# A recurrence with a mixture of experts behind it: projection just in time, and experts only for the tokens that chose them

## The edit

Units of 64 steps (128 tokens) replace the blocks of 128. The projection of a unit is computed during the unit before it and stays on chip. The shared expert of the unit before runs for its 128 tokens between the steps. For each token DVE, PE and POOL work out its two experts and its place in each expert's list, and write token number and gate to lists in DRAM. From unit 5 on, each unit works off two tiles: DVE picks the expert with most waiting tokens, POOL fetches the list's next 128 entries, the rows of x and the output's rows by indirect DMA, PE computes that expert for these rows, and POOL writes the output rows back. Behind the last step follow the last unit's shared expert and 16 tiles for what is left. That is 72 tiles of 128 rows in all, where before 16 blocks of 256 tokens went through 8 experts each.

```diff
-    TB = P
-    NB = T // TB
+    U = P // B
+    NU = T // U
+    SLOTS = [2 if n >= NE else 0 for n in range(NU)]          # NE = 5
+    TILES = 2 * (NU - NE) + 2 + FLUSH
...
-    xts = nc.dram_tensor("x_channels", [NB, P, KC * N], f32).ap()
-    xws = nc.dram_tensor("xw_channels", [P, G, LEAD + T + 2], f32).ap()
+    xrows = nc.dram_tensor("x1_rows_all", [NTOK, C], f32).ap()
+    lists = nc.dram_tensor("expert_lists", [E * REG, 2], i32).ap()
...
+                put(tiles, ("T", 0), KC, 0.15)                 # plan of a unit: piece, matmuls, us of one
+                put(has_s, "ROWS", KC, 0.15, 2)
+                put(has_s, "LOG", 14, 0.03, 3)
+                put(tiles, ("U", 0), JC * KC * 3, 0.057, 4)
+                ups(0, 4), ups(1)
+                put(tiles, ("D", 0), JC * 3, 0.218)
+                downs(0), ups(2), downs(1)
+                put(has_x, "XT", KC, 0.15, 5)
...
+                put(has_x, "XW", JC * KC * 3, 0.057, 12)
...
+        def pe_tile_up(pe, t, e, lo, hi, o):
...
+                mm = nc.tensor.matmul(o[:, j * P:(j + 1) * P], we1[:, ds(e + (q * PART + k * C + j * P), P)],
+                                      xgp[:, u, k, :], start=(r == 0), stop=(r == KC * 3 - 1))
+        def pool_unit(pool, n, has_s, tiles, pick):
+            m, t = n - 1, (n - NE) * 2
+            if tiles and (t.above(0)):
+                pool_y(pool, t - 1)
+            if has_s:
+                pool_pow(pool, m)
+            if tiles:
+                pool_base(pool, t, n - 1)
+                pool_y(pool, t)
+                pool_base(pool, t + 1, n - 1)
+            if has_s:
+                pool_entries(pool, m)
+            if pick:
+                for a in range(2):
+                    pool_tile_in(pool, t + (2 + a), n)
...
+            for n in range(6):
+                pe_unit(pe, Num(n), plan_of(n))
+            with pe.Fori(3, NU // 2 - 1) as q:
+                for c in range(2):
+                    pe_unit(pe, Num(c, q, 2), plan_of(6 + c))
+            for n in range(NU - 2, NU):
+                pe_unit(pe, Num(n), plan_of(n))
+            pe_unit(pe, Num(NU), plan_of(NU), rnn=False)
+            for f in range(FLUSH + 2):
...
```

More of the change, by code:

```diff
@@ L252, in x_load @@
[L252 to L285, removed]
@@ new lines, in rnn_then_moe_kernel, with job_source @@
+        PREP = {prep_step(i): i for i in range(2 * JOBS)}
+        assert len(PREP) == 2 * JOBS and max(PREP) < NE * U
+        STAGED = {prep_step(2 * (g - 2) + 1): g for g in range(SHARED_JOBS + 2, JOBS)}
+        def job_source(g):
+            if g < 8:
+                w, h, kp = (w1, w3)[g // 4], g % 4 // 2, g % 2
+                return w[kp * 2 * P:(kp + 1) * 2 * P, h * C:(h + 1) * C]
+            if g < SHARED_JOBS:
+                return w2[(g - 8) * 2 * P:(g - 7) * 2 * P, :]
+            w, r = divmod(g - SHARED_JOBS, 2 * E)
+            e, kp = divmod(r, 2)
+            return (W1e, W2e)[w][e, kp * 2 * P:(kp + 1) * 2 * P, :]
@@ new lines, in down_load, with rows_store @@
+        def down_load(sp, m, j):
+            if m.above(0) or j >= 4:
+                sp.wait_ge(down_done, (m * JS + (j - 3)).v())
+            sp.dma_start(sd[:, j % 4, :, :].rearrange("p q c -> p (q c)"), scd[j, :, :]).then_inc(sd_in[j % 4], 16)
+        def rows_store(sp, m):
+            sp.wait_ge(acc_set, (m + 1).v())
+            if not m.above(0):
+                sp.wait_ge(rows_zero, 64)
+            for b in range(B):
+                sp.dma_start(xrows.rearrange("(b t) c -> b t c", b=B)[b, ds((m * U).v(), U), :],
+                             acc[b * U:(b + 1) * U, :]).then_inc(rows_out, 16)
@@ new lines, in base_store, with sp_unit @@
+        def base_store(sp, m):
+            sp.wait_ge(added, (m + 1).v())
+            if not m.above(0):
+                sp.wait_ge(out_zero, 64)
+            for b in range(B):
+                sp.dma_start(out[b, ds((m * U).v(), U), :], acc[b * U:(b + 1) * U, :]).then_inc(base_out, 16)
+        def sp_unit(sp, n, pl, further, x_next, prep=False):
+            m = n - 1
+            for s in range(U):
+                for what, k in pl.sp[s]:
+                    if what == "ROWS":
+                        rows_store(sp, m)
+                    if what == "SU" and (k + 2 < JS or further):
+                        up_load(sp, m if k + 2 < JS else n, (k + 2) % JS)
+                    if what == "SD" and (k + 4 < JS or further):
+                        down_load(sp, m if k + 4 < JS else n, (k + 4) % JS)
+                    if what == "XT" and x_next:
+                        x_load(sp, n + 2)
+                if prep and n.v() * U + s in STAGED:
+                    stage_load(sp, STAGED[n.v() * U + s])
+                    if STAGED[n.v() * U + s] in (16, 18, 20, 22):
+                        zero_rows(sp, out_rows, STAGED[n.v() * U + s] // 2 - 8, out_zero)
+            if pl.s:
+                base_store(sp, m)
@@ L344, in _ @@
         @block.sync
         def _(sp):
-            for c in range(2):
-                x_load(sp, 0, c)
+            x_load(sp, Num(0))
             with nc.allow_non_contiguous_dma(reason="a few KB of constants, once"):
@@ new lines, in _ @@
+            x_load(sp, Num(2))
+            sp.wait_ge(parts_out[0], 16)
+            sp.wait_ge(parts_out[1], 16)
+            for j in range(2):
+                up_load(sp, Num(0), j)
+            for j in range(4):
+                down_load(sp, Num(0), j)
+            for n in range(6):
+                sp_unit(sp, Num(n), plan_of(n), True, n > 0, prep=True)
+            with sp.Fori(3, NU // 2 - 1) as q:
+                for c in range(2):
+                    sp_unit(sp, Num(c, q, 2), plan_of(6 + c), True, True)
@@ new lines, in pool_entries @@
+        def pool_entries(pool, m):
+            pool.wait_ge(entry_ready, (m + 1).v())
+            if not m.above(0):
+                pool.wait_ge(lists_set, 16)
+            nc.gpsimd.reg_add(lists_end, never, E * REG - 1)
+            for s in range(2):
+                nc.gpsimd.indirect_dma_start(out=lists, out_offset=bass.IndirectOffsetOnAxis(ap=sloti[:, s:s + 1], axis=0),
+                                             in_=mt[:, s, :], in_offset=None,
+                                             bounds_check=lists_end, oob_is_err=False).then_inc(entry_out, 16)
@@ new lines, in _ @@
+            nc.gpsimd.memset(yt, 0.0).then_inc(consts, 1)
+            nc.gpsimd.memset(mb[:, :, :], 0).then_inc(consts, 1)
+            nc.gpsimd.memset(mt[:, :, :], 0).then_inc(consts, 1)
+            for n in range(1, 6):
+                pool_unit(pool, Num(n), True, n >= NE, n + 1 >= NE)
+            with pool.Fori(3, NU // 2 - 1) as q:
+                for c in range(2):
+                    pool_unit(pool, Num(c, q, 2), True, True, True)
+            for n in range(NU - 2, NU + 1):
+                pool_unit(pool, Num(n), True, True, True)
@@ L573, in pe_logits @@
-        def pe_logits(pe, m, b):
-            o = rbk[:, b * E:(b + 1) * E]
-            for k in range(KC):
-                for q, u in THREE:
-                    nc.tensor.matmul(o, x1p[:, u, k, b * TB:(b + 1) * TB], rwp[:, q, k, :],
-                                     start=(k == 0 and q + u == 0), stop=False)
-            for q in range(2):
-                last = nc.tensor.matmul(o, ones[0:1, :], trp[0:1, q, b * E:(b + 1) * E], start=False, stop=(q == 1))
-            last.then_inc(logits, 1)
@@ new lines, in pe_step, with pe_xt @@
+            mm.then_inc(z_ready, 1)
+        def pe_xt(pe, n, lo, hi, tile=None):
+            for k in range(lo, hi):
+                if k == 0:
+                    pe.wait_ge(x_in[n.mod(2)], ((n.div(2) + 1) * 32).v())
+                    if tile is not None:
+                        pe.wait_ge(y_ready, (tile + 1).v())
+                    elif n.above(0):
+                        pe.wait_ge(xt_ready, n.v())
+                tr = nc.tensor.transpose(db[0][:, k * P:(k + 1) * P], xn[:, n.mod(2), k * P:(k + 1) * P], ident[:, :])
+                if k == KC - 1:
+                    tr.then_inc(xt_ps, 1)
@@ new lines, in pe_xw @@
+        def pe_xw(pe, n, lo, hi, has_s):
+            for i in range(lo, hi):
+                j, r = divmod(i, KC * 3)
+                k, t = divmod(r, 3)
+                q, u = THREE[t]
+                if i == 0:
+                    pe.wait_ge(xp_ready, (n + 1).v())
+                    if has_s:
+                        pe.wait_ge(rank_used, (n - 1).v())
+                    elif n.above(0):
+                        pe.wait_ge(xw_ready, (n * KC).v())
+                mm = nc.tensor.matmul(ub[1][:, j * P:(j + 1) * P], wpart(wx, q, k, j * P, P), xp[:, u, k, :],
+                                      start=(r == 0), stop=(r == KC * 3 - 1))
+                if i == KC * KC * 3 - 1:
+                    mm.then_inc(xw_ps, 1)
@@ new lines, in pe_rows, with pe_logits @@
+        def pe_rows(pe, m, lo, hi):
+            for k in range(lo, hi):
+                if k == 0:
```

(144 more changed lines are left out.)

1432 lines of the change are left out of this document (726 added, 706 removed).

## What the kernel has to compute

```python
# x (2, 2048, 512), h0 (2, 512); Wx, Wh 512x512
xw = jnp.einsum('ntd,dh->nth', x, Wx) + b
def step(prev_h, xw_t):
    next_h = jnp.tanh(xw_t + prev_h @ Wh)          # 2048 steps, one behind the other
    return (next_h, next_h)
x = x + hs                                          # hs: all states
# mixture: one shared expert (512 -> 1024 -> 512) for all tokens, 8 routed (512 -> 512 -> 512), top 2
shared = jax.nn.silu(xf @ w1) * (xf @ w3) @ w2
s = jax.nn.sigmoid(jnp.concatenate([xf, tf], axis=-1) @ router_W)
_, topk_idx = jax.lax.top_k(s + router_bias, K)     # K = 2 of E = 8
...
h = jax.nn.gelu(jnp.einsum('nc,ech->enh', xf, W1e), approximate=False)
y = jnp.einsum('enh,ehc->enc', h, W2e)
routed = jnp.einsum('ne,enc->nc', combine, y)
x = x + (shared + routed) / 3
```

## The kernel as it stood

| | before |
|---|---|
| time, median of three | 4095.26 us |
| span of the profiled execution | 4046.7 us |
| PE busy | 3792.7 us (94%) |
| DVE, ACT busy | 1474.2 us (36%), 1349.5 us (33%) |
| chain that ended last | PE 88%, DMA 8%, issue 3% |
| routed experts, PE matmuls (L609, L628 with we) | 787.3 + 779.3 us busy |
| recurrence, PE matmuls (L510, L515) | 1120.9 + 1114.0 us busy |
| shared expert, PE matmuls (L598, L628 with stream) | 450.8 + 190.1 us busy |

### Its profile

One profiled execution on the slowest core, in us unless ns is written; L12 is line 12 of the kernel. 1 busy time (PEld: TensorE's weight loads), 2 busy tenths in 40 slices (PEclk: granted clock), 3 DMA queues, 4 the chain that ended last, 5 costly groups with the idle time before them and its releaser, 6 DMA issues.

```text
span 4046.7 us, 198795 instructions
## 1 busy us (share of the span) xinstructions
PE 3792.7 (94%) x80080; PEld 3125.3 (77%) x80080; DVE 1474.2 (36%) x5817; ACT 1349.5 (33%) x7744; POOL 187.9 (5%) x265
## 2 busy tenths in 40 slices
PE   6756799999999999999999999999999999999999
PEld 5545687887878787887878788787878788787886
DVE  3221243433333343433333343333334343333333
ACT  4432233332333333333333333232333333333332
POOL 1000100000000000000000000000000000000000
PEclk7556699998999999999999999998999999899999
DMA  8998410102010010202011010202011010201010
GB/s 186 172 111 82 65 35 19 59 3 78 3 63 17 30 51 7 71 3 78 3 51 30 19 60 2 78 3 67 14 35 45 14 64 3 78 3 51 27 37 16
DMA packets 109803, 185.18 MB, mean 46 GB/s; under 512 B 40992, under 2 KB 64544, under 8 KB 105120
## 3 DMA queue, kind: packets, MB, share of 16 engines
q1 hardware_dynamic: 109472, 180.44, 20.1%
HBM read 150.00 MB, written 30.42 MB: 45 GB/s over the span
## 4 chain that ended last, share of the span: by engine, by line
PE 88%; DMA 8%; issue 3%; ACT 0%; DVE 0%; SPq 0%; POOL 0%; another core or an unknown queue 0%; ACTq 0%; DVEq 0%; POOLq 0%
PE db L628 21%; PE zb L515 20%; PE zb L510 18%; PE ub L609 17%; PE ub L598 10%; DMA xw_channels<-acc 7%; PE ub L545 1%; PE db L570 1%; DMA x_channels<-x 0%; DMA stream<-shared_up_parts 0%; PE ub L578 0%; DMA stream<-in_L_cond_w 0%; PE db L528 0%; ACT hp L714 0%; ACT acc L744 0%
## 5 line engine op out<-in xcount | busy, mean ns | idle before, releaser
L510 PEld LDWEIGHTS zb<-hp,wh 128*128 128x128 f16 x32768 | 1132.4, 97 | 440.8 <-ACT hp L714 167.6
L510 PE MATMUL zb<-hp,wh 128*128 128x2 f16 x32768 | 1120.9, 164 | 175.1 <-ACT hp L714 132.5
L714 ACT ACTIVATE hp<-pre 128x8 f16<-128x8 f32 x2048 | 427.7, 209 | 2427.3 <-DVE pre L931 2426.9
L515 PE MATMUL zb<-hp,wh 128*128 128x4 f16 x32768 | 1114.0, 164 | 46.6 <-issue 44.3
L515 PEld LDWEIGHTS zb<-hp,wh 128*128 128x128 f16 x32768 | 969.1, 96 | 53.6 <-issue 45.1
L935 DVE TENSOR_TENSOR hp<-hist,hp 128x8 f16<-128x8 f16 (+1 forms) x2048 | 381.2, 186 | 1202.0 <-ACT hist L715 1201.5
L609 PE MATMUL ub<-x1p,we 128*128 128x256 f16 x6144 | 787.3, 272 | 0.0
L931 DVE TENSOR_REDUCE pre<-zb 128x8 f32<-128x24 f32 x2048 | 371.4, 181 | 1141.4 <-PE zb L515 1084.4
L628 PE MATMUL db<-we,hid 128*128 x3072 | 779.3, 377 | 0.0
L609 PEld LDWEIGHTS ub<-x1p,we 128*128 x6144 | 543.5, 97 | 57.8
L598 PE MATMUL ub<-x1p,stream 128*128 128x256 f16 x3072 | 450.8, 300 | 12.7 <-DMA stream<-shared_up_parts 8.7
(11 more groups left out here) (80 smaller groups left out, 1008.2 us busy)
## 6 DMA issues: line engine op xcount, KB each, us to landing
stream<-shared_up_parts SPq DMA_DIRECT2D x128, 512.0 KB, 3.3
stream<-shared_down_parts SPq DMA_DIRECT2D x32, 1024.0 KB, 4.8
xn<-in_x SPq DMA_DIRECT2D x32, 256.0 KB, 2.9
stream<-in_L_cond_W1e SPq DMA_DIRECT2D x8, 1024.0 KB, 15.2
stream<-in_L_cond_W2e SPq DMA_DIRECT2D x8, 1024.0 KB, 5.9
out<-acc SPq DMA_DIRECT2D x16, 512.0 KB
x_channels<-x SPq DMA_DIRECT2D x30, 256.0 KB
xw_channels<-acc SPq DMA_DIRECT2D x15, 512.0 KB
```

The source lines that it names most:

```text
L510: nc.tensor.matmul(z[par][:, j, 0, :], wpart(wh, 1, k, j * P, P), hp[:, k, 0, :, 0], start=(j == 0 and k == 0), stop=False, skip_group_che ...
L515: last = nc.tensor.matmul(z[par][:, j, 0:2, :], wpart(wh, 0, k, j * P, P), hp[:, k, :, :, 0], start=False, stop=(k == KC - 1), skip_group_ ...
L714: nc.scalar.activation(hp[:, :, 0, :, :], pre[:, :, :, :], ACT.Tanh, scale=1.0 / WS).then_inc(h_hi, 1)
```

## Timing with the edit

The kernel now needs 5.0% more time.

The kernel after takes 4296.48 us (median of four, 4295.77 to 4298.11) against 4093.24 us: a ratio of 1.0501 (95% interval 1.0486 to 1.0516). It is 5% slower. The profiled execution of the kernel before was a short one, a span of 4046.7 us, some 45 us under what its median implies (the gap between span and time is 2 us); that of after is 4294.6 us, as its median implies. So differences between the two traces understate by up to 45 us what the kernel before spends.

What follows compares the result with a forecast made beforehand. PE was taken to set the pace, with the chain right behind it; setup 40, steps 130, 450 and 2850, last unit 35 and tiles 145 made 3650, plus 30 to 48 for the gap: 3680 us, range 3470 to 3930.

Steps and rivals of the forecast that it cites:

- setup until the first step: Before the recurrence starts in the kernel after: setup put at 40 us.
- 64 steps of unit 0: Unit 0 of the kernel after, with little beside the steps and a low clock: 130 us.
- 256 steps with weight splits: Steps of the kernel after that have weight splits beside them: 1.75 us each, 450 us.
- 1728 steps with tiles: Remaining steps: 1.65 us each, 1.60 and some for small chained DVE and ACT operations in the way; 2850 us.
- last unit alone and 16 tiles: The end: last unit alone 35 us; 16 tiles tied by gather, add and scatter, some 9 us each, 145 us.
- gap between span and time: Added to the 3650 us sum of the parts: 30 to 48 us, giving 3680 us.
- the chain's floor: Experts' part steps: with less work beside it a step shrinks from 1.67 to some 1.60 us and no further.
- The rival: Recurrence: PE no longer full, clock not granted; 32 matmuls take 1.76 us, steps 2.5 us, near 5200 us; chance slower 0.06.
- The first 128 steps: Kernel before: about 475 us, PE half idle at half clock, DMA engines full; on-chip projection needs none of that traffic.
- The step across a block's start: Kernel before, each block's start: some 6 us of waiting and slow steps behind it, counted among the larger gains.

## Review

### Why the prediction was wrong

The forecast was 3680 us, faster; the kernel is 5% slower. Its sum, term by term against the trace of after:

| | forecast, us | measured, us |
|---|---|---|
| setup until the first step | 40 | 20 |
| 64 steps of unit 0 | 130 | 119.5 |
| 256 steps with weight splits | 450 (1.75 each) | 454.0 (1.77) |
| 1728 steps with tiles | 2850 (1.65 each) | 3255 (1.88) |
| last unit alone and 16 tiles | 35 + 145 | 446 |
| gap between span and time | 30 to 48 | 2 |

**The main cause is TensorE's clock.** The step that failed is that the 1728 steps would run at full clock, so that less work beside the recurrence leaves a step at the chain's floor of some 1.6 us. The granted clock was 0.50 over the whole recurrence (the window from 20 to 3849 us), against 0.96 in the blocks before. At half clock the matmuls that were kept take as long as twice as many columns did at full clock (nine of 128 columns 0.83 us, eight of 256 had taken 0.79), so the saved three quarters of the routed work brought nothing per step.

Four runs show that it is the clock, and that taking work out is what takes it away. With the routed experts' matmuls of the kernel before cut to half their columns, the clock there fell to 0.50 and was 1.00 in the shared expert's steps, which had kept theirs (175 us and 45 us of one block); the kernel took 4079.45 us against 4046.27, slower with far less to do. With two useless matmuls of 512 columns added to every step of the kernel after, the clock was 0.92 over the 2048 steps and they took 3736 us instead of 3829. With one added, the clock came and went: 1.61 us a step in a stretch at 0.94, where the same 51 steps had taken 1.86, and 2.21 us in a stretch at 0.55, in the same program. And with 24 useless matmuls at the start of each unit and none in the steps, the one step that fell wholly in the 7 us of full clock took 1.47 us instead of 1.79, with its own work alone.

From 1.87 us, the average of all steps, to 1.61 us is 0.26 us; over 2048 steps an estimate of 530 us for what the half clock costs. That all steps of the kernel after would take 1.61 us or less at full clock without added work was not seen: it was never granted that clock, and padding it in cost part of the gain. Which property of the work wins the clock stays open: the number of columns and the width of the matmuls were never varied apart.

The Trainium skill, "TensorE: Matmul & The Clock Gate", in the section "HAM oscillation", puts a half clock down to gaps in which PE waits for data, and advises to pad thin work. With the padding the two added matmuls agree. With the gaps this trace does not: PE was busy 964 of the 1000 us from 2000 to 3000 us, and the clock was 0.50. It did pause for 3.3 to 3.8 us once in every two units, where its loop starts again; but from 320 to 780 us, ahead of the first such pause, it was never idle for more than 1.1 us and the clock was 0.50 as well, and with two matmuls added the pauses stayed and the clock was 0.96. There the measurement decides: being busy was not enough here.

**The second cause is the end.** Last unit and 16 tiles were put at 180 us and took 446 us; the kernel before needs 125 us behind its last step. A tile was put at 9 us and had a period of 27.3 us. The forecast had the parts (gather, add, scatter), but not that four indirect DMAs follow one another, 10.4 us in all (1 us on POOL for each, and 2.1 to 2.4 us of waiting for the output write and the list fetch to land), with PE's 11 us, most of them at the half clock, and 4.5 us of DVE and ACT between them, and nothing overlapped. With the fetches issued one tile earlier the period was 13.5 us and the part behind the last step 184 us shorter. The whole kernel took 4107.38 us, 1.0158 of the kernel before on the same chip (4043.33 us) instead of 1.0501. By these ratios the mistake is worth about two thirds of the measured loss; the 184 us are nine tenths of the 203 us by which the medians differ, and the two disagree because the kernel before is 1.2% faster on that chip and the steps of the kernel after only 0.3%. Either way the kernel does not win with it mended: the steps would have to.

Against the kernel before the steps were forecast to give 470 us (3430 instead of 3899) and gave 70; the end was forecast to cost 55 us more (180 against 125) and cost 321. With the steps as forecast the span would be 3896 us, well under the 4047 us of before; with the end as forecast 4029 us, barely under it. The kernel before took some 45 us more in the runs beside the kernel after than in its trace, so what the steps really gave is up to 115 us.

**The rival was the right one, with the wrong size.** The strongest way to end slower was named as "with PE no longer full the clock is not granted", at 5200 us and with a chance of 0.06. Part of that is wrong: PE was busy 94% of the recurrence, and the clock was withheld all the same. And the price assumed that the recurrence's 32 matmuls take 1.76 us at half clock. They take 0.98 us (from 2003.87 to 2004.85 us in the trace) against 0.88 us at full clock, as their 2 or 4 columns are not what they spend their time on. The Trainium skill has a floor for this in "TensorE: Matmul & The Clock Gate", section "Wait — 56ns, not 53.3ns?": start to start never drops below about 25 ns however small the matmul. The traces have 28 ns at full clock and 31 ns at half. So the half clock cost an estimated 530 us and not 1500. And it was worth more than a chance of 0.06: the kernel before had shown 0.52 to 0.65 through its preparation, where the steps had less wide work beside them, though there PE also waited, so that the two could not be told apart.

**What was right.** The first 128 steps did shrink, from 426 us to 235 (the forecast had read some 475 for them, which takes in seven steps more). The step across a block's start took 7.3 to 8.9 us, 14 times; what is left of it is 5.2 to 5.7 us, 11 times, at the turn of PE's loop, some 40 us that the forecast did not have. The chain's floor of about 1.6 us was high: the step of 1.67 us in which PE came 0.16 us behind the tanh gives 1.51, and at full clock single steps of 1.47 and 1.52 us were measured. The traffic of weights and lists, 75 to 84 GB/s, delayed little: PE waited for the shared expert's weights 2.9 us in all.

### What to carry to other kernels

Before wide matmuls are taken out from between the small ones of a latency chain, cost what is left at half clock as well, and test the clock with a cheap cut of the old kernel (here: half the columns) before the new one is written; a high busy share is no promise of it. If the rest runs at half the clock, halving it gains nothing; either take out far more, or keep the matmuls wide. And work moved behind a chain must be costed as a period with every DMA, engine turn and wait in it, unless the program issues the fetches ahead.

### What the hardware showed that was not expected

- Granted clock 0.50 for 3.8 ms with PE busy 94 to 97% of it, in a program in which 32 of about 38 matmuls of a step have 2 or 4 columns.
- Behind 24 matmuls of 512 columns in a row (8 us) the clock was full for about 7 us, 4 of them in the steps that followed, and then half again.
- The clock follows parts of a program. It was 1.00 in the steps of the routed experts and of the shared expert alike; with the routed experts cut to half their columns, in as many matmuls, it was 0.50 in their steps and still 1.00 in most of the shared expert's.
- One program can alternate between full and half clock in stretches of tens of us. With 512 columns more in every step it did so (0.72 over the execution), and filled up with some 510 a step too (0.65; 4456 to 4586 us from run to run); with 1024 more in every step it was at 0.94 to 0.96 behind the first 600 us.
- Matmuls of 2 or 4 columns come 28 to 31 ns apart, nearly the same at either clock.
